# Attention beside experts: the first batch's q/k path, its stores in plain rows, and its tail steps each in a slot of their own

## The chip, the cores and the metric

One core of one Trainium2 chip runs the whole program. The metric is the device time of one execution in microseconds. Engines: TensorE (PE), VectorE (DVE), ScalarE (ACT), GpSimd (POOL) and SyncE (SP), which here only issues DMAs. Each engine works through its own instructions in order and waits on semaphores that the others raise.

## What is computed

Four batches of 1024 tokens with 1024 features go through an attention block and a mixture of experts, each followed by a layer norm and a residual sum:

```python
def attn(x):                       # 8 heads of 16 features
    qk = (x @ Wqk_w.T + Wqk_b).reshape(b, n, H, E, 2)
    v = (x @ Wv_w.T + Wv_b)
    attn = softmax(q @ k^T) / sqrt(128)
    return (attn @ v) @ Wo_w.T + Wo_b
def ffn(h):                        # 3 experts, top 2
    gate_scores = softmax([h, ratio of mean abs of text and vision rows] @ gate_w + gate_b)
    top_val, top_idx = top_k(gate_scores, 2)
    # experts of a whole batch are those of its first token; weights are per token
    out = sum_i top_val_i * (act_e(h @ w1[e] + b1[e]) @ w2[e] + b2[e])   # tanh, gelu, silu
x = x + layernorm(attn(layernorm(x)))
x = x + layernorm(ffn(layernorm(x)))
```

## The kernel before, in words

**Arithmetic.** Every product that needs more than half precision is made from two fp16 halves of each operand (a high half, and a low half that is the rest), in three passes over eight blocks of 128 features (`THREE`, `NPROD` = 24 matmuls of 512 columns). ScalarE writes a high half from PSUM, VectorE the low half as PSUM minus high half.

**Jobs.** A batch has two expert jobs, each of 16 groups of layer 1 (lines 969, 1123, 1415) and 16 groups of layer 2 (lines 980, 1434); in the code these are layer 0 and layer 1. A group takes three slots; a job takes 96, a batch `SLOTS` = 192. While the experts of batch b run, the attention of batch b + 1 is woven between their thirds. The first batch's attention has no expert beside it: it takes slots 0 to `FIRST` - 1.

**Slots.** There is no scheduler at run time. Each engine's program is one loop over the same slots K, and tables (`Plan`) say which step stands in which slot: `bare_plan()` for batch 0, `beside_plan()` for the others. A slot fixes only the order of instructions on each engine; how long it lasts is what the semaphores make of it. SyncE's loop is such an order too, with its waits: a DMA that waits for a result holds all later ones.

**The steps of a batch's attention**, by the names of their functions. `front_stats`, POOL's `finish_stats("x")`, `front_normal` (the x norm); `front_tile`, `front_high`, `front_low` (line 1225; x turned by PE and split). `qk_unit` on PE (line 773): four units (q and k, two halves of the tokens). ScalarE adds the bias and writes `qk32` in SBUF (line 1053); VectorE casts it into the high half (1251) and subtracts for the low half (1252). `store_qk` (line 440) writes both halves to HBM, `place_qk` (lines 455 to 459) reads them back, with the heads spread over partitions, into `qa` and `kz`. `v_unit` (line 789) makes v in eight units; in batch 0 all in one PSUM bank. `maxima` (PE line 814, VectorE 1270 and 1274): 64 products of the q and k halves, reduced to row maxima; the first `WIDE` of batch 0 take two banks at a time, the others half a bank pair each. After 16 of them `join_maxima`, `turn_maxima` (PE 831), a high and a low half, `store_maxima` (line 465) and `place_maxima` (line 475) put the maxima as two more rows under q, so that the score product (PE 846, 64 `PAIRS`) comes out less its maximum and ScalarE's exponential (line 1073) needs no bias. `values` (PE 860) multiplies by v, `copy_out`, `back` and `head_outputs` divide by the sums after each of four units of 16 pairs.

**The tail of a tile of 128 tokens**, eight a batch: `heads_tile` (890), its two halves, `output_tile` (PE 900), `y_tile` (VectorE 1314 and statistics), POOL's `finish_stats("y")`, ScalarE's norm (line 1028), POOL's `residual` (line 679), `x1_tile` statistics, POOL's `finish_stats("x1")`, ScalarE's norm of x1, `tail_tile` (PE turn, 915), `tail_high` (1108), `tail_low` (VectorE 1225), `tail_abs` (1111), `gate_tile` (924). After the eighth the sums, the gate and the order of the jobs (VectorE, ending with line 1384); then SyncE reads the order and loads the first weights (line 526). Tiles 0 to 3 need units 0 and 1 of the scores, tiles 4 to 7 all four.

**Splitting the weights.** The experts' weights lie in HBM as fp32. 48 pieces (`NSPLIT`; 24 for each layer) are loaded (line 501), split on POOL in three instructions (lines 692, 694, 696), and saved to `scr_w` (line 507), in a ring of four buffers. `SPLIT_SLOT` puts them into slots. At the slot of piece n SyncE saves piece n - 3 and loads piece n + 1. Layer 1 of job 0 waits for all 48 saves.

Of the kernel before, what the change touches and what calls it, by code (L numbers as in the profile page):

```python
# [6 lines left out]
ALU = mybir.AluOpType  # L7
# [25 lines left out]
FIRST = 121  # L33
# [16 lines left out]
WIDE = 24  # L50
# [3 lines left out]
class Plan:  # L54
# [63 lines left out]
def beside_plan(front, lags, qk, v, maxima, scores, heads, hlags, hidden, glags, sums, onward):  # L118

    return Plan(  # L120
# [3 lines left out]
        maxima={maxima + i: i for i in range(MAXIMA)}, join=table(maxima + 16 * u + 16 for u in range(UNITS)),  # L124
        scores={scores + i: i for i in range(PAIRS)}, values={scores + 2 * i + 2: i for i in range(STEPS)},
        copy={scores + 16 * u + 16: u for u in range(UNITS)}, heads=table(heads), project=moved(heads, hlags[0]),
        y_evac=moved(heads, hlags[1]), y_norm=moved(heads, hlags[2]), x1=moved(heads, hlags[3]), hnorm=table(hidden),
        hturn=moved(hidden, glags[0]), hsplit=moved(hidden, glags[1]), gate=moved(hidden, glags[2]), sums=sums,
        order=sums + 7, onward=onward)
# [3 lines left out]
BESIDE = beside_plan(front=(0, 3, 6, 9, 17, 20, 23, 26), lags=(1, 3, 3, 4), qk=(14, 15, 31, 32),  # L133
                     v={16: (0, 1), 17: (2, 3), 33: (4, 5), 34: (6, 7)}, maxima=38, scores=62,
# [7 lines left out]
SPLIT_SLOT = {(9, 10, 12)[n] if n < 3 else 13 + 16 * (n - 3) // 5 if n < 25 else 112 + 2 * (n - 25) if n < 28  # L142
              else FIRST + 1 + 2 * (n - 28): n for n in range(NSPLIT)}
# [8 lines left out]
def program(nc, io, scr, out, ctx):  # L152
# [34 lines left out]
    qk32 = at("qk32", [P, BANK], F32, r1 + 40 * kb)  # L187
# [89 lines left out]
    qk32_ready = sem("qk32_ready")  # L277
# [105 lines left out]
    def v_bank(b, u):  # L383
        return QKV[u % 2 if b else 0]
# [32 lines left out]
    def _(sp):  # L417
# [16 lines left out]
        def store_qk(b, n):  # L434
            half, m = QK_ORDER[n]
            sp.wait_ge(qk_split, b * 4 + n + 1)
            if b:
                sp.wait_ge(qk_placed[n], b * 64)
            for i in range(2):
                sp.dma_start(scr["qk"][m, :, i, :, half * BANK:(half + 1) * BANK], qks[:, 2 * m + i, :]  # L440
                             ).then_inc(qk_stored[n], 16)

        def place_qk(b, n):
# [6 lines left out]
            cols = slice(half * BANK, (half + 1) * BANK)  # L450
            for j in range(2):
                r = j * HR
                src = scr["qk"][m, j].rearrange("i (e hp) t -> (i e) hp t", hp=HP)[:, :, cols]
                if m == 0:
                    sp.dma_start(qa[r:r + 2 * E, :, cols], src).then_inc(qk_placed[n], 16)
                    sp.dma_start(qa[r + 2 * E:r + 3 * E, :, cols], src[0:E]).then_inc(qk_placed[n], 16)
                else:
                    sp.dma_start(kz[r:r + E, :, cols], src[0:E]).then_inc(qk_placed[n], 16)
                    sp.dma_start(kz[r + E:r + 3 * E, :, cols], src).then_inc(qk_placed[n], 16)

        def store_maxima(b, u):
# [200 lines left out]
    def _(pool):  # L662
# [43 lines left out]
        for K in range(NSLOT):  # L706
# [19 lines left out]
            if b is not None:  # L726
# [5 lines left out]
                if k in s.y_norm:  # L732
                    residual(b, s.y_norm[k])
                if k in s.y_evac:
                    finish_stats("y", b, s.y_evac[k])
                if k in s.x1:
                    finish_stats("x1", b, s.x1[k])
# [814 lines left out]
```

## Time and profile before

| | us |
|---|---|
| median of 3 runs (2122.19 to 2132.74) | 2127.01 |
| the profiled execution, its time | 2124.5 |
| its span, first to last instruction | 2122.8 |
| PE busy in the span | 1957.4 (92%) |
| VectorE, ScalarE, POOL busy | 974.0, 723.6, 495.7 |

The time of an execution is its span and 1.7 us around it. Busy shares are means over stages that are bound by different things; the rows below are cut by stage. In a timeline a row gives start and duration in us, engine, line, operation, tiles, and in brackets the idle time before it with its releaser. In a windows row "x24" counts instructions. SPq is SyncE issuing a DMA; its time is that of the issue, not of the transfer.

### The profile page before, as it was taken

What the parts mean: (1) busy time and instruction counts of PE and PEld (TensorE: products, weight loads), DVE (VectorE), ACT (ScalarE), POOL (GpSimd) and SP (SyncE); (2) the same over time, 40 slices, a digit from 0 to 9 for tenths busy, and PEclk for the clock granted to TensorE, in tenths of its full rate; (3) what the DMA queues carried; (4) which work ended last, traced back from release to release, by engine and by line L of the source; (5) the groups of instructions that cost most, each with busy time, mean ns of one, the idle gap of its engine ahead of it and who ended that gap; (6) DMA issues with size and microseconds to landing.
All of it is one profiled execution on the core that took longest, in us unless ns stands there. A gap on an engine that the chain in (4) does not pass through costs nothing.

```text
span 2122.8 us, 27086 instructions
## 1 busy us (share of the span) xinstructions
PE 1957.4 (92%) x10944; PEld 848.4 (40%) x10944; DVE 974.0 (46%) x1508; ACT 723.6 (34%) x876; POOL 495.7 (23%) x582
## 2 busy tenths in 40 slices
PE   5677567969999999999999999999999999999998
PEld 3311234423333454543333454543333454444443
DVE  7675553446533455346543355446543353122122
ACT  3056521213445443222445442222445342220211
POOL 7386465620002242000002252000002152000013
PEclk9789769989999999999999999999999999999999
DMA  5575276351121346221212346321212244212323
GB/s 177 191 259 171 78 270 211 124 218 62 69 88 72 131 159 230 101 85 51 80 71 90 110 159 229 124 85 50 70 66 105 100 169 143 116 60 80 123 83 131
DMA packets 92119, 264.87 MB, mean 125 GB/s; under 512 B 10064, under 2 KB 46160, under 8 KB 83280
## 3 DMA queue, kind: packets, MB, share of 16 engines
q1 hardware_dynamic: 91984, 263.06, 34.8%
q8 instruction: 86, 1.41, 0.3%
q14 instruction: 49, 0.40, 0.1%
HBM read 181.10 MB, written 81.92 MB: 124 GB/s over the span
## 4 chain that ended last, share of the span: by engine, by line
PE 78%; DVE 8%; DMA 5%; POOL 4%; ACT 2%; issue 2%; SPq 1%; POOLq 0%; DVEq 0%; ACTq 0%
PE ps L980 28%; PE ps L969 28%; PE ps L860 6%; PE ps L773 4%; PE ps L814 4%; PE ps L846 3%; DMA scr_qk<-qks 2%; POOL xres L679 1%; PE ps L900 1%; DVE mpart L1274 1%; PE ps L915 1%; PE ps L752 1%; PE ps L789 1%; DMA wring<-scr_w 1%; DVE ht L1225 1%
## 5 line engine op out<-in xcount | busy, mean ns | idle before, releaser
L980 PE MATMUL ps<-wring,hid 128*128 128x512 f16 x3072 | 704.9, 382 | 16.3 <-DMA wring<-scr_w 16.3
L969 PE MATMUL ps<-ht,wring 128*128 128x512 f16 x3072 | 697.0, 381 | 6.6 <-DMA wring<-scr_w 6.6
L980 PEld LDWEIGHTS ps<-wring,hid 128*128 128x128 f16 x3072 | 288.7, 98 | 403.5 <-issue 91.8
L969 PEld LDWEIGHTS ps<-ht,wring 128*128 128x128 f16 x3072 | 294.1, 98 | 381.9 <-issue 56.6
L1073 ACT ACTIVATE p<-ps 128x1024 f32<-128x1024 f32 x256 | 261.1, 1025 | 333.4 <-PE ps L846 332.8
L1270 DVE TENSOR_REDUCE mpart<-ps 128x2 f32<-128x1024 f32 x216 | 264.4, 1225 | 228.0 <-PE ps L814 227.2
L1415 DVE TENSOR_TENSOR hid<-act,hid 128x512 f16<-128x512 f32 x128 | 99.9, 780 | 371.9 <-ACT hid L1124 371.8
L1123 ACT ACTIVATE act<-ps,b 128x512 f32<-128x512 f32 x128 | 87.8, 686 | 365.4 <-PE ps L969 365.3
L666 POOL TENSOR_TENSOR vare_y<-mv_y,eps 128x1 f32<-128x1 f32 x32 | 6.1, 192 | 738.6 <-DVE mv_y L1219 738.6
L1434 DVE SCALAR_TENSOR_TENSOR zt<-ps,tvs,zt 128x512 f32<-128x512 f32 x128 | 95.3, 744 | 173.7 <-PE ps L980 173.7
L860 PE MATMUL ps<-p,v 128*32 128x512 f32 x1024 | 140.4, 621 | 0.5 <-ACT p L1073 0.5
L814 PE MATMUL ps<-kz,qa 48*128 48x512 f16 x512 | 111.8, 406 | 22.4 <-DVE mpart L1274 12.8
L666 POOL TENSOR_TENSOR vare_o<-mv_o,eps 128x1 f32<-128x1 f32 x32 | 6.1, 191 | 477.6 <-DVE mv_o L1443 477.6
L846 PE MATMUL ps<-qa,kz 50*128 50x512 f16 x512 | 105.8, 394 | 7.9 <-ACT p L1073 4.6
L773 PE MATMUL ps<-xt,wqkv 128*128 128x512 f16 x384 | 90.0, 392 | 12.7 <-DVE xt L1225 12.7
L1028 ACT ACTIVATE zt<-zt,shift_o,rstd_o 128x1024 f32<-128x1024 f32 x32 | 39.6, 1239 | 160.2 <-POOL shift_o L673 159.9
L1124 ACT ACTIVATE hid<-ps,b 128x512 f16<-128x512 f32 x128 | 87.5, 684 | 0.0
L814 PEld LDWEIGHTS ps<-kz,qa 48*128 48x128 f16 x512 | 26.4, 93 | 143.7 <-issue 68.3
L685 POOL TENSOR_TENSOR zt<-zt,x1b 128x1024 f32<-128x1024 f32 x32 | 76.0, 2375 | 31.6 <-ACT zt L1028 26.4
L752 PE MATMUL ps<-ident,xa 128*128 128x128 f32 x256 | 39.2, 306 | 32.2 <-DVE xa L1237 19.5
L679 POOL TENSOR_TENSOR xres<-y_a,xres 128x1024 f32<-128x1024 f32 x22 | 51.8, 2354 | 68.3 <-ACT y_a L1028 68.3
L1043 ACT ACTIVATE xt<-ps 128x1024 f16<-128x1024 f32 x32 | 32.5, 1020 | 95.3 <-PE ps L752 95.3
(140 smaller groups left out, 1614.5 us busy)
## 6 DMA issues: line engine op xcount, KB each, us to landing
wring<-scr_w SPq DMA_DIRECT2D x64, 1024.0 KB, 5.9
scr_w<-wso SPq DMA_DIRECT2D x36, 512.0 KB, 6.5
xa<-in_x SPq DMA_DIRECT2D x32, 512.0 KB, 5.9
xres<-in_x SPq DMA_DIRECT2D x32, 512.0 KB, 4.3
scr_x<-xres SPq DMA_DIRECT2D x32, 512.0 KB, 2.6
scr_z<-zt SPq DMA_DIRECT2D x32, 512.0 KB, 2.9
zt<-scr_z SPq DMA_DIRECT2D x32, 512.0 KB, 4.2
x1b<-scr_x SPq DMA_DIRECT2D x32, 512.0 KB, 4.0
```

Of the source, the lines that this page charges most:

```text
L773: last = pe.matmul(ps[:, qk_bank(b, n), :], wqkv[:, w, c, m * HD:(m + 1) * HD], x_half(b, half)[a][:, c, :], start=i == 0, stop=i == NPROD ...
L814: last = pe.matmul(ps[:, max_bank(b, i) + j, :], qa[rows, hp, qt * P:(qt + 1) * P], kz[rows, hp, kh * BANK:(kh + 1) * BANK], start=True, s ...
L846: last = pe.matmul(ps[:, score_bank(b, i) + j, :], kz[rows, hp, kt * P:(kt + 1) * P], qa[rows, hp, qh * BANK:(qh + 1) * BANK], start=True, ...
L860: last = pe.matmul(ps[32 * j:32 * (j + 1), O_BANK, :], v32[:, row:row + 32], probs_at(b, i)[:, j, :], start=kt == 0, stop=kt == TT - 1)
L969: last = pe.matmul(dst, wring[:, slot, c, w, f % 2 * P:(f % 2 + 1) * P], ht[a][:, c, half * BANK:(half + 1) * BANK], start=third == 0 and ...
L980: last = pe.matmul(dst, hid[a][:, c, t * P:(t + 1) * P], wring[:, 2 * dh:2 * dh + 2, c, w, :], start=c == 0 and i == 0, stop=c == DC - 1 a ...
L1073: nc.scalar.activation(probs_at(b, step)[:, 2 * pair:2 * pair + 2, :], ps[:, bank:bank + 2, :], ACT.Exp).then_inc(exp_done, 1)
L1123: nc.scalar.activation(act32[:, n % 2, :], ps[:, EXPERT[g % 2], :], func, bias=bias, scale=1.0 / WS)
L1124: nc.scalar.activation(hid[0][:, f, cols], ps[:, EXPERT[g % 2], :], func, bias=bias, scale=1.0 / WS).then_inc(act_done, 1)
L1270: nc.vector.reduce_max(mpart[:, kh, col:col + 5:4], ps[:, bank:bank + 2, :], AX.X).then_inc(max_free, 2)
L1415: nc.vector.tensor_tensor(hid[1][:, f, cols], act32[:, n % 2, :], hid[0][:, f, cols], ALU.subtract).then_inc(hid_done, 1)
L1434: ins = nc.vector.scalar_tensor_tensor(out=z, in0=ps[:, EXPERT[g % 2], :], scalar=tvs[:, col:col + 1], in1=z, op0=ALU.mult, op1=ALU.add)
```

## The change

All of it concerns the attention; the experts' groups are as they were.

- **q and k.** `qk32` is gone. ScalarE adds the bias in place in PSUM, then copies the bank to the high half; VectorE only subtracts, reading PSUM. The banks are free with `qk_split`, and the next products on them wait for that.
- **Rows.** `scr_qk` is [2, 2, 128, 1024]: a store is 128 rows on both sides. A place is six loads of 16 partitions instead of four. The maxima's store is two DMAs, and store and place stand in one slot.
- **v** in batch 0 takes banks 6 and 5 in turn; its units come one step (3 slots) earlier.
- **Order in a slot on PE**: the turn of the maxima stands ahead of the maxima of that slot.
- **Batch 0** has 237 slots for 121. Scores begin at slot 35 (37 before): 42 of them, one a slot, beside the maxima, then 22 at listed slots up to 139. Each step of a tile's tail (POOL's finishes, residual, halves, abs and others) has its own table. wo and the gate weights are split at slot 11 instead of 9.
- **Batches 1 to 3**: x statistics two slots later, norm and turn with a slot more after them, q/k and v 1 to 3 slots later, maxima and scores 2 slots later.
- **Split slots**: pieces 3 to 22 as before, 23 at slot 111, 24 to 26 at 217, 221 and 225, and 27 to 47 at `FIRST` + 1 + 15 (n - 27) // 8; before, 3 to 24 in the first 80 slots, 25 to 27 at 112, 114 and 116, and 28 to 47 at `FIRST` + 1 + 2 (n - 28).

```diff
-FIRST = 121
+FIRST = 237
-WIDE = 24
+WIDE = 22
...
-    first, last = 37, range(105, 109)
+    first = 35
+    pairs = (77, 79, 83, 84, 87, 89, 94, 97, 101, 102, 106, 107, 110, 114, 115, 120, 121, 126, 127, 134, 138, 139)
+    exps = (78, 81, 84, 87, 89, 91, 96, 99, 102, 104, 107, 109, 111, 116, 118, 122, 125, 129, 134, 137, 139, 141)
+    steps = (85, 90, 94, 103, 108, 122, 124, 129, 132, 140, 144)
...
-        maxima={13 + i: i for i in range(MAXIMA)}, join=table(29 + 16 * u for u in range(UNITS)),
-        scores={first + i: i for i in range(PAIRS)}, values={first + 2 * i + 3: i for i in range(STEPS)},
-        copy={first + 16 * u + 17: u for u in range(UNITS)},
-        heads=table((78, 81, 84, 90, *last)), project=table((79, 82, 85, 91, *moved(last, 1))),
-        y_evac=table((79, 82, 85, 91, *moved(last, 1))), y_norm=table((81, 84, 87, 93, *moved(last, 2))),
-        x1=table((83, 86, 89, 95, *moved(last, 3))), hnorm=table((85, 88, 91, 97, *moved(last, 4))),
-        hturn=table((87, 92, 94, 103, *moved(last, 4))), hsplit=table((88, 93, 95, 104, *moved(last, 5))),
-        gate=table((106, 107, 108, 109, *moved(last, 6))), sums=115, order=119, onward=119)
+        maxima={13 + i: i for i in range(MAXIMA)}, join=table((29, 45, 61, 77)),
+        mturn=table((30, 46, 62, 78)), mlow=table((31, 47, 63, 83)),
+        mstore=table((31, 47, 63, 83)),
+        scores=table((*range(first, first + 42), *pairs)), exps=table((*range(first, first + 42), *exps)),
+        values=table((*range(first + 3, first + 42, 2), 77, *steps)),
+        copy=table((52, 68, 101, 146)), back=table((53, 69, 116, 148)),
+        hout=table((54, 70, 120, 150)), heads=table((77, 88, 105, 128, 152, 153, 166, 184)),
+        heads_high=table((77, 93, 106, 131, 154, 157, 169, 187)), heads_low=table((78, 94, 110, 132, 155, 159, 175, 187)),
+        project=table((80, 98, 111, 135, 158, 163, 177, 189)), y_evac=table((84, 101, 114, 138, 161, 169, 181, 194)),
+        y_fin=table((90, 107, 120, 144, 167, 177, 189, 201)), y_norm=table((94, 127, 132, 147, 170, 180, 191, 203)),
+        resid=table((97, 130, 135, 150, 172, 184, 195, 206)), x1=table((107, 135, 144, 156, 178, 189, 200, 211)),
+        x1_fin=table((110, 139, 147, 159, 181, 192, 204, 215)), hnorm=table((114, 144, 158, 162, 184, 196, 206, 217)),
+        hturn=table((117, 146, 161, 171, 187, 199, 210, 220)), hhigh=table((120, 150, 164, 173, 189, 201, 215, 223)),
+        hlow=table((123, 152, 167, 176, 192, 204, 218, 225)), habs=table((152, 155, 166, 175, 194, 209, 213, 225)),
+        gate=table((154, 167, 173, 180, 195, 206, 222, 228)), sums=231, order=235, onward=235)
...
-BESIDE = beside_plan(front=(0, 3, 6, 9, 17, 20, 23, 26), lags=(1, 3, 3, 4), qk=(14, 15, 31, 32),
-                     v={16: (0, 1), 17: (2, 3), 33: (4, 5), 34: (6, 7)}, maxima=38, scores=62,
+BESIDE = beside_plan(front=(2, 5, 8, 11, 18, 21, 24, 27), lags=(2, 4, 4, 5), qk=(17, 18, 33, 34),
+                     v={19: (0, 1), 20: (2, 3), 35: (4, 5), 36: (6, 7)}, maxima=40, scores=64,
...
-        return QKV[u % 2 if b else 0]
+        return QKV[u % 2] if b else (6, 5)[u % 2]
...
             for i in range(2):
-                sp.dma_start(scr["qk"][m, :, i, :, half * BANK:(half + 1) * BANK], qks[:, 2 * m + i, :]
+                sp.dma_start(scr["qk"][m, i, :, half * BANK:(half + 1) * BANK], qks[:, 2 * m + i, :]
                              ).then_inc(qk_stored[n], 16)
...
             for j in range(2):
-                r = j * HR
-                src = scr["qk"][m, j].rearrange("i (e hp) t -> (i e) hp t", hp=HP)[:, :, cols]
-                if m == 0:
-                    sp.dma_start(qa[r:r + 2 * E, :, cols], src).then_inc(qk_placed[n], 16)
-                    sp.dma_start(qa[r + 2 * E:r + 3 * E, :, cols], src[0:E]).then_inc(qk_placed[n], 16)
-                else:
...
+                for slot in range(3):
+                    r = j * HR + slot * E
+                    dst, i = (qa, slot % 2) if m == 0 else (kz, slot // 2)
+                    sp.dma_start(dst[r:r + E, :, cols], src[i, j][:, :, cols]).then_inc(qk_placed[n], 16)
...
-                if k - 2 in s.join:
-                    store_maxima(b, s.join[k - 2])
-                if k - 3 in s.join:
-                    place_maxima(b, s.join[k - 3])
+                if k in s.mstore:
+                    store_maxima(b, s.mstore[k])
+                    place_maxima(b, s.mstore[k])
...
-            nc.scalar.activation(qk32[:], ps[:, qk_bank(b, n), :], ACT.Identity, bias=bqk[:, m:m + 1],
-                                 scale=1.0 / WS).then_inc(qk32_ready, 1)
+            nc.scalar.activation(bank, bank, ACT.Identity, bias=bqk[:, m:m + 1], scale=1.0 / WS).then_inc(qk_whole, 1)
+            act.wait_ge(qk_whole, b * 4 + n + 1)
+            nc.scalar.activation(qks[:, 2 * m, :], bank, ACT.Copy).then_inc(qk_high, 1)
...
-            link(nc.vector.tensor_copy(qks[:, 2 * m, :], qk32[:]))
-            nc.vector.tensor_tensor(qks[:, 2 * m + 1, :], qk32[:], qks[:, 2 * m, :], ALU.subtract
+            dve.wait_ge(qk_high, b * 4 + n + 1)
+            nc.vector.tensor_tensor(qks[:, 2 * m + 1, :], ps[:, qk_bank(b, n), :], qks[:, 2 * m, :], ALU.subtract
                                     ).then_inc(qk_split, 1)
...
-                if b == 0 and k == 9:
+                if b == 0 and k == 11:
```

## Rows read from the trace of the kernel before

**Rows 1.** Windows: us, each engine's busy time, granted clock, DMA share, GB/s.

```profile
58.00:108.00 50.00, 33.84 (x234) 18.15 (x231) 34.09 (x37) 0.96 (x2) 22.11 (x16) 0.71 0.52 178
...
108.00:175.00 67.00, 53.91 (x308) 10.49 (x308) 50.35 (x90) 40.37 (x43) 55.92 (x42) 0.91 0.81 281
...
175.00:233.00 58.00, 41.17 (x222) 11.78 (x223) 24.25 (x46) 41.55 (x50) 27.77 (x35) 0.82 0.27 91
...
233.00:282.60 49.60, 21.30 (x266) 16.61 (x266) 31.28 (x78) 20.74 (x28) 29.78 (x37) 0.67 0.37 139
...
290.00:460.00 170.00, 132.03 (x756) 67.07 (x755) 68.48 (x78) 30.77 (x44) 93.00 (x73) 0.90 0.60 213
...
475.00:2122.00 1647.00, 1626.52 (x8931) 698.11 (x8930) 712.88 (x1109) 563.87 (x686) 226.73 (x328) 1.00 0.30 106
```

**Rows 2.** Waits of PE, 290 to 470 us: total, times, longest.

```profile
PE ps L752 <- DVE xa L1237: 19.5, 4, 14.0
PE ps L980 <- DMA wring<-scr_w: 16.3, 1, 16.3
```

**Rows 3.** SyncE's timeline: a q/k store and a maxima store, and what follows each.

```profile
854.34 1.14 SPq L440 DMA_DIRECT2D scr_qk<-qks  x2
862.19 0.63 SPq L455 DMA_DIRECT2D qa<-scr_qk  x1
...
128.85 0.33 SPq L465 DMA_DIRECT2D scr_m<-ms  x1
130.20 1.24 SPq L475 DMA_DIRECT2D qa<-scr_m  x2
```

**Rows 4.** Windows, while that q/k store lands.

```profile
855.50:862.00 6.50, 6.50 (x48) 3.56 (x47) 1.12 (x2) 0.69 (x1) 0.00 (x0) 1.00 0.13 40
```

**Rows 5.** The page's DMA issues: count, KB each, us to landing.

```profile
scr_x<-xres SPq DMA_DIRECT2D x32, 512.0 KB, 2.6
```

**Rows 6.** Timeline of PE: the first score product.

```profile
108.21 0.61 PE L846 MATMUL ps<-qa,kz 50*128 50x512 f16 x2 [3.34 <-DMA qa<-scr_m]
```

**Rows 7.** Chain of waits, first 110 us: start, us, what.

```profile
38.92 1.46 DVE wo L1212
...
47.68 7.46 PE ps L773 x24
...
57.64 10.46 DMA scr_qk<-qks
...
98.26 7.23 DMA scr_m<-ms
```

**Rows 8.** Groups of DVE: 58 to 108 us, then 108 to 175 us.

```profile
L1270 DVE TENSOR_REDUCE mpart<-ps 128x2 f32<-128x1024 f32 x24 | 29.1, 1221 | 15.5 <-PE ps L814 15.5
...
L1274 DVE TENSOR_REDUCE mpart<-ps 128x1 f32<-128x512 f32 x76 | 47.8, 684 | 17.4 <-PE ps L814 16.9
```

**Rows 9.** Groups of ACT, then one of DVE, 175 to 282.6 us.

```profile
L1073 ACT ACTIVATE p<-ps 128x1024 f32<-128x1024 f32 x26 | 26.0, 1027 | 8.3 <-PE ps L846 8.3
L1028 ACT ACTIVATE xn<-xres,shift_x,rstd_x 128x1024 f32<-128x1024 f32 x8 | 10.0, 1247 | 0.0
...
L1225 DVE TENSOR_TENSOR ht<-ps,ht 128x1024 f16<-128x1024 f32 x8 | 9.8, 1224 | 19.3 <-ACT ht L1108 19.3
```

**Rows 10.** Timeline of DVE, last four tiles of the first batch.

```profile
249.21 0.64 DVE L1217 BATCH_NORM_STATS2 stats_x<-xres 128x6 f32<-128x512 f32 x1
...
272.80 1.22 DVE L1225 TENSOR_TENSOR ht<-ps,ht 128x1024 f16<-128x1024 f32 x1 [3.18 <-ACT ht L1108]
...
282.44 0.16 DVE L1384 CAST jobs<-jt 1x2 int32<-1x2 f32 x1
```

**Rows 11.** Chain of waits, 360 to 462 us.

```profile
371.44 1.54 DVE xa L1237
...
424.08 6.15 DMA wst<-in_w
...
460.02 4.00 PE ps L980 x9
```

More of the change, by code:

```diff
@@ L66 @@
     join: dict
+    mturn: dict
+    mlow: dict
+    mstore: dict
     scores: dict
+    exps: dict
     values: dict
     copy: dict
+    back: dict
+    hout: dict
     heads: dict
+    heads_high: dict
+    heads_low: dict
     project: dict
     y_evac: dict
+    y_fin: dict
     y_norm: dict
+    resid: dict
     x1: dict
+    x1_fin: dict
     hnorm: dict
     hturn: dict
-    hsplit: dict
+    hhigh: dict
+    hlow: dict
+    habs: dict
     gate: dict
@@ L118, in beside_plan @@
 def beside_plan(front, lags, qk, v, maxima, scores, heads, hlags, hidden, glags, sums, onward):
+    joins = [maxima + 16 * u + 16 for u in range(UNITS)]
+    copies = [scores + 16 * u + 16 for u in range(UNITS)]
+    pairs = {scores + i: i for i in range(PAIRS)}
     return Plan(
@@ L123, in beside_plan @@
         v={k: tuple((u, 0, NPROD) for u in us) for k, us in v.items()}, v_evac=v,
[L124 to L129, printed above, removed]
+        maxima={maxima + i: i for i in range(MAXIMA)}, join=table(joins), mturn=moved(joins, 1), mlow=moved(joins, 2),
+        mstore=moved(joins, 3), scores=pairs, exps=pairs, values={scores + 2 * i + 2: i for i in range(STEPS)},
+        copy=table(copies), back=moved(copies, 1), hout=moved(copies, 2), heads=table(heads),
+        heads_high=table(heads), heads_low=table(heads), project=moved(heads, hlags[0]), y_evac=moved(heads, hlags[1]),
+        y_fin=moved(heads, hlags[1]), y_norm=moved(heads, hlags[2]), resid=moved(heads, hlags[2]),
+        x1=moved(heads, hlags[3]), x1_fin=moved(heads, hlags[3]), hnorm=table(hidden), hturn=moved(hidden, glags[0]),
+        hhigh=moved(hidden, glags[1]), hlow=moved(hidden, glags[1]), habs=moved(hidden, glags[1]),
+        gate=moved(hidden, glags[2]), sums=sums, order=sums + 7, onward=onward)
 BARE = bare_plan()
-BESIDE = beside_plan(front=(0, 3, 6, 9, 17, 20, 23, 26), lags=(1, 3, 3, 4), qk=(14, 15, 31, 32),
-                     v={16: (0, 1), 17: (2, 3), 33: (4, 5), 34: (6, 7)}, maxima=38, scores=62,
+BESIDE = beside_plan(front=(2, 5, 8, 11, 18, 21, 24, 27), lags=(2, 4, 4, 5), qk=(17, 18, 33, 34),
+                     v={19: (0, 1), 20: (2, 3), 35: (4, 5), 36: (6, 7)}, maxima=40, scores=64,
                      heads=(103, 110, 117, 124, 147, 151, 155, 159), hlags=(2, 3, 5, 6),
@@ L464, in store_maxima @@
                 sp.wait_ge(m_placed[u], b * 32)
-            sp.dma_start(scr["m"][u].rearrange("i r n -> r i n"), ms[0:16, u % 2, :, :]).then_inc(m_stored[u], 16)
+            for i in range(2):
+                sp.dma_start(scr["m"][u, i], ms[0:16, u % 2, i, :]).then_inc(m_stored[u], 16)
         def place_maxima(b, u):
             qh, g = u // 2, u % 2
-            sp.wait_ge(m_stored[u], (b + 1) * 16)
+            sp.wait_ge(m_stored[u], (b + 1) * 32)
             if b:
@@ L731, in _ @@
                     nc.gpsimd.tensor_scalar(wqkv[:, 0], wqkv_raw[:], WS, 1.0, ALU.mult, ALU.mult).then_inc(w_high, 1)
[L732 to L737, printed above, removed]
+                if k in s.resid:
+                    residual(b, s.resid[k])
+                if k in s.y_fin:
+                    finish_stats("y", b, s.y_fin[k])
+                if k in s.x1_fin:
+                    finish_stats("x1", b, s.x1_fin[k])
             if K in SPLIT_SLOT:
@@ L823, in turn_maxima @@
             if u == 0:
-                pe.wait_ge(qk32_ready, (b + 1) * 4)
+                pe.wait_ge(qk_split, (b + 1) * 4)
                 if b:
@@ L841, in scores @@
                 pe.wait_ge(exp_done, i - 1)
+            if b == 0 and i == 0:
+                pe.wait_ge(v_done, TT)
             if b == 0 and i == 1:
@@ L1006, in _ @@
                 values(b, s.values[k])
-            if k - 1 in s.copy:
-                back(b, s.copy[k - 1])
+            if k in s.back:
+                back(b, s.back[k])
             if k in s.heads:
```

94 lines of the change are left out of this document (46 added, 48 removed).

## The prediction

> **What bounds the kernel now.** I read the stages first [rows 1]. From 475 us on TensorE (PE) is busy 1626.5 of 1647 us at full clock, and the edit changes none of its matmuls there. So whatever moves lies ahead of 460 us: the first batch with no expert beside it (to 282.4 us, when the job order is written), and layer 0 of the first job (290 to 460 us), where PE is busy 132 of 170 us. PE's waits in that second stretch are two: 19.5 us for normalised x tiles, 16.3 us for the weights of layer 1 [rows 2]. Then the chain of waits, to see what those and the early stages wait on, and SyncE's timeline, for its in-order queue is in the chain again and again.
>
> The queue shows the main thing. A q or k store is two DMAs of 128 KB; in a quiet stretch they are issued at 854.34 and the loads that wait for them go out at 862.19: 7.85 us, 6.7 after the last issue [rows 3]. Meanwhile the 16 DMA engines are 0.13 busy at 40 GB/s [rows 4]: two of sixteen. The destination's outermost dimension is 2 (`scr["qk"][m, :, i]`). The maxima's store, outer dimension 16, lands 1.35 us after its issue [rows 3]. Four such stores a batch hold everything behind them in SyncE's queue: split saves and loads, place loads, x loads.
>
> **Plain rows.** The store is written as 128 rows on both sides. If the outer dimension is the cause, the landing falls from 6.7 us to between 1.35 (the small store) and 2.7 us (an x1 store of 512 KB lands in 2.6, [rows 5]); I take 2.6, nearest in kind. Each place gets six loads for four: 2 x 0.6 us more issue. Net 2.9 us a store less on SyncE, 11 a batch. The Trainium skill, DMA: Bandwidth & Descriptors, "Why a DMA increments its semaphore by 16 and not by 1", says that the engines used are the largest number up to 16 that divides the slowest dimension of both sides; by that rule 2 engines become 16, and the trace agrees (0.13). The maxima's store becomes two issues, +0.35 us, four times a batch, on the path only in batch 0.
>
> **To the first score (108.2 us now, [rows 6]).** Three waits stand in the chain [rows 7]. (a) VectorE splits wo and the gate weights (38.9 to 45.4) ahead of the low halves of x tiles 6 and 7, and the second half's q/k starts at 47.68. Moved behind them, and with the cast gone to ScalarE, those low halves end near 40.3: 7.4 us earlier. (b) Stores 0 and 1 land faster: the first maxima needs place 1, now 54.0 + 2.7. Store 0 at 32, place to 39, store 1 lands 42.5, place to 46.2, landed 48.9; v 0 and 1 in two banks don't wait. First maxima near 49.5 instead of 58. (c) Store 2 queues behind 2 MB of saved weights, landing near 56, place landed 62.6, so maxima 8 starts about 63 against 72.6. From there 15 reduces of 1.22 us with half as much again in idle and v work [rows 8] bring maxima 15 at 74 and its low half at 79. SyncE then has three split saves and loads ahead of the maxima's store, so 3 MB in the queue; two pairs cost it 7.2 us before [rows 7], three cost 9 to 10: landed 89, placed 92, **first score 92.5: -15.7 us**. If DMA is less in the way, -20; if PE is at half clock there (it was at 0.71, [rows 1]), -8.
>
> **Maxima beside scores.** The loop is untouched: VectorE 2 x 0.68 us a maxima, waiting 17.4 us for PE in 67 [rows 8]; 1.71 us a slot (68.6 us over 40 slots). Scores begin two slots sooner after the maxima, so 42 slots run so: **+3.4 us**. The turn ahead of the maxima gains at most 0.4 us four times. Scores 16 and 32 now come four slots (6.8 us) after the low half instead of six; the store, its landing, the place and its landing take 5.2, so this hides unless a split's transfer is ahead: 0 to 4 us, I take 0.
>
> **The tail (176.8 to 282.4, 105.6 us).** Now 24 pairs are woven with tiles 0 to 3 in fixed slots, and ScalarE is busy 41.6 of 58 us, DVE 24.3 [rows 1]: nobody is full, all wait for one another. ScalarE waits 8.3 us for PE before exps, VectorE 19.3 us for high halves [rows 9]. After: 22 exps x 1.03 = 22.6, and the steps that the table puts before slot 146 (4 head halves, 3 y and 2 x1 normalisations of 1.25, a high half, a copy) 9: 31.6 us of ScalarE [rows 9]. At 88% that is 36 us against 56; at the old 72% it is 44, at 100% 32. Copy, turn and divide: 3 us. Then the last four tiles: before 40 us. The residuals' loop (POOL 2.35, its finish 1.0, ScalarE 1.25) keeps its 4.9 us a tile. But x1 statistics of tile 4 ran at 249.21, after y 6, though the residual was done at 246.4; so four turns came late and in line, the last low half at 272.80, the order at 282.44 [rows 10]. With x1 ahead, the last turn follows its residual, some 4.6 us sooner; but the rest of tiles 1 to 3 (11 us of ScalarE) moves in here. I take 38 (34 to 44). Gate and sums 9, unchanged. Sum 86: **-19.6 us** (-8 to -28).
>
> **Layer 0 of job 0 (170 us).** After the gate, 7.4 us to the first expert matmul stay. POOL's split waits for its load, the load stands behind place 1 in SyncE's queue, and the x statistics stand behind that split: normalised x at 371.44, PE idle 14 us of the 19.5 [rows 2, 11]. The new slots put the load of that split ahead of the store and faster stores shorten the rest: the 14 us go; the other 5.5 stay. At the end the last loads stood behind two stores and two places: wst loaded 424.1, POOL, save, and 12.5 us after issue the weights, PE at 460.02 [rows 11]. New: two stores 4.1 us faster each, less 2.4 of issue, and the slots leave one split rather than three behind the last store: about 37 us from the second q/k product to layer 1, against 33 of PE work left: 4 us of idle for 16.3. With 2 us of clock recovered: **-28 us** (-12 to -36). One split more lies in this stretch (21 for 20), 4.3 us on POOL, hidden by the 42 us that it idles for wst now.
>
> **The rest.** Each q/k bank is freed after ScalarE 0.69 (in place in PSUM) + 0.60 (the copy of osb is this shape) and VectorE 0.69, with gaps 2.4 us, where 0.9 was enough; the next user, the second v of the next slot, comes an expert third (1.8) and a v product (1.4) later: hidden by 0.8. If PSUM in place cost double, or an expert evacuation stood ahead, it is up to 1.5 us, six times: +9 at worst, -2 at best (VectorE is 0.9 us lighter a unit); taken 0. VectorE's subtraction was 2.5 us in two of batch 0's, beside POOL; from PSUM between 0.6 and 2.5, taken 0.7. The shift of batches 1 to 3 by two slots moves work that PE covers.
>
> **Sum.** 2124.5 (this execution, 1.7 us outside its span; the median of the three is 2127.0, 0.1% more, which I leave) - 15.7 + 3.4 - 19.6 - 28 = 2064.6. I say **2064**.
>
> **The rivals.** *Forecast, 0.60.*
> *The tail does not tighten (0.17).* The tiles interlock in other places, as before at 72% of ScalarE: 44 + 3 + 44 + 9 = 100, 14 more, and some stall of scores 16 and 32: 2064 + 17 = 2081. For it: no engine was full, and slots fix an order, not a time. Against: the idle has names in the rows, and the order changes exactly there.
> *Stores stay slow (0.06)*, the change doesn't do what it says: 1 KB pieces, not the outer dimension, set 6.7 us. Then 4 us a store come back, plus the issues: +8 to the first score, +4 in the first stall, +11 at the last weights: 2087. [Rows 4] speak against it.
> *All goes better (0.13):* the first score at 88, tail 76, layer 0 PE-bound at 134: 2042.
> *Slower (0.02): PE's clock.* Spreading PE thinly over the scores and tail leaves it at 1.2 GHz. It was granted 0.91 and 0.82 from 108 to 233 us with 53.9 and 41.2 us busy [rows 1]: 82.8 us of work at full clock, 165.6 at half, and with 15 us of waits 181 where I count 108. +73: 2137, 0.6% slower. It decides only if the granted clock is near 0.5 all through this stretch; at 0.8 it costs nothing more. It fell to 0.67 only where PE was busy 43%. The Trainium skill, TensorE: Matmul & The Clock Gate, Part 1, has the clock throttled by default and released by activity, which is this rival's ground.
> The last 0.02 is an unforeseen stall of 40 us and more, ending within 0.5% of before.
>
> **Numbers.** 0.5% of this kernel (10.6 us) is about what a measurement can tell from no change. Faster by more 0.96, within 0.02, slower 0.02. The terms' own bounds give 2046 to 2083 around the forecast; to hold eight in ten I take in most of both neighbours: 2040 to 2086.
>
> **What would show it.** A q or k store landing in under 3.5 us at a DMA share far over 0.13; first maxima near 50 and first score near 92; order written near 250; no 14 us idle before a front turn after it; PE's wait for layer 1 weights under 8 us; from there to the end 1663 us, as now. Wrong if the store still takes 7.8 us, if the gate comes after 262, or if the stretch behind layer 1's start grows by over 10 us through v products waiting for `qk_split`.

## The result, and the profile after

The changed kernel takes 2062.74 us (median of four, 2058.18 to 2064.74) beside 2124.6 us for the kernel before: a ratio of 0.9702, 95% interval 0.9666 to 0.9738. Forecast were 2064 and 2040 to 2086. Its profiled execution took 2063.17 us with a span of 2061.5, against 2124.5 and 2122.8.

The windows of the changed kernel, cut at its own events: first half-bank maxima, first score, the rise of the clock, last maximum, order written, first expert matmul, layer 1's start; then what is behind it. Columns as in [rows 1].

```profile
49.00:88.20 39.20, 23.13 (x208) 11.91 (x206) 28.55 (x33) 1.54 (x3) 20.40 (x15) 0.86 0.64 218
88.20:115.00 26.80, 25.36 (x91) 3.50 (x91) 14.76 (x24) 12.34 (x13) 25.61 (x19) 0.50 0.65 230
115.00:163.90 48.90, 38.53 (x247) 7.98 (x245) 39.55 (x74) 31.02 (x33) 32.72 (x24) 1.00 0.69 238
163.90:248.10 84.20, 53.73 (x467) 26.77 (x463) 58.91 (x119) 58.56 (x75) 56.40 (x72) 0.80 0.40 144
248.10:255.80 7.70, 0.58 (x3) 0.53 (x4) 4.03 (x20) 1.28 (x1) 0.74 (x2) 0.50 0.67 202
255.80:398.80 143.00, 128.29 (x752) 65.52 (x753) 62.66 (x73) 33.46 (x48) 94.26 (x74) 0.97 0.73 261
420.00:2061.00 1641.00, 1617.57 (x8904) 694.77 (x8902) 706.75 (x1096) 569.63 (x694) 227.56 (x328) 0.99 0.29 106
```

The same cuts in both profiled executions give the terms of the sum (the last maximum of the kernel before starts at 176.91, 0.1 us behind the recorded cut at 176.8):

| stretch | before, us | after, us | measured | predicted |
|---|---|---|---|---|
| to the first score | 108.2 | 88.2 | -20.0 | -15.7 |
| maxima beside scores, to the last maximum | 68.7 | 75.7 | +7.0 | +3.4 |
| tail, to the order written | 105.5 | 84.2 | -21.3 | -19.6 |
| to the first expert matmul | 7.4 | 7.7 | +0.3 | 0 |
| layer 0 of job 0 | 170.1 | 143.0 | -27.1 | -28 |
| from there to the end | 1662.8 | 1662.7 | -0.1 | 0 |
| sum | | | -61.2 | -60 |

The stores, in SyncE's timeline. First one in layer 0, then the third and fourth of batch 0 and the first store of maxima, each with the place that waits for it:

```profile
306.05 0.81 SPq L468 DMA_DIRECT2D scr_qk<-qks  x2
308.26 3.80 SPq L484 DMA_DIRECT2D qa<-scr_qk  x6
...
48.14 1.62 SPq L468 DMA_DIRECT2D scr_qk<-qks  x2
54.10 3.73 SPq L484 DMA_DIRECT2D kz<-scr_qk  x6
...
62.91 2.16 SPq L468 DMA_DIRECT2D scr_qk<-qks  x2
69.88 3.90 SPq L484 DMA_DIRECT2D qa<-scr_qk  x6
...
79.07 1.57 SPq L491 DMA_DIRECT2D scr_m<-ms  x2
85.53 1.36 SPq L501 DMA_DIRECT2D qa<-scr_m  x2
```

In the first pair 1.4 us lie between the last issue and the place, where it was 6.7 [rows 3]; I had taken 2.6. The other three went out behind 2 to 3 MB of weights and let the place go 4.3, 4.8 and 4.9 us after their last issue: a fast store still waits its turn in the DMA queue.

The waits of PE from 240 to 470 us (total, times, longest) hold the two of [rows 2], both shorter. The first matmul's wait for its weights is as before (6.9 us for 6.6), and the wait for the order is longer (10.1 us for 5.0), as the gate is:

```profile
PE ps L962 <- DVE jobs L1411: 10.1, 1, 10.1
PE ps L777 <- DVE xa L1269: 8.0, 3, 3.8
PE ps L996 <- DMA wring<-scr_w: 6.9, 1, 6.9
PE ps L1007 <- DMA wring<-scr_w: 6.7, 1, 6.7
```

### The profile page after: what moved, and what is told of

Same layout as the page of the kernel before. It is cut to its first block, busy times and chain, and to the rows that moved or that the text cites. A ratio compares the mean times of both kernels' runs of the same rounds, so it can differ in the third digit from the quotient of the medians.

```text
span 2061.5 us, 27120 instructions
## 1 busy us (share of the span) xinstructions
PE 1939.9 (94%) x10944; PEld 839.1 (41%) x10944; DVE 962.3 (47%) x1494; ACT 733.5 (36%) x892; POOL 494.4 (24%) x582
## 4 chain that ended last, share of the span: by engine, by line
PE 79%; DVE 7%; POOL 4%; DMA 4%; ACT 2%; issue 2%; SPq 2%; POOLq 0%; DVEq 0%; ACTq 0%
PE ps L996 29%; PE ps L1007 28%; PE ps L887 6%; PE ps L839 4%; PE ps L798 4%; PE ps L873 3%; POOL xres L704 1%; PE ps L927 1%; PE ps L814 1%; DVE mpart L1301 1%; DMA wst<-in_w 1%; PE ps L942 1%; PE ps L777 1%; DVE mpart L1297 1%; DMA scr_qk<-qks 1%
## 5 line engine op out<-in xcount | busy, mean ns | idle before, releaser
L996 PEld LDWEIGHTS ps<-ht,wring 128*128 128x128 f16 x3072 | 293.7, 98 | 383.2 <-issue 57.5
L704 POOL TENSOR_TENSOR xres<-y_a,xres 128x1024 f32<-128x1024 f32 x22 | 51.7, 2351 | 75.7 <-ACT y_a L1055 75.7
L1301 DVE TENSOR_REDUCE mpart<-ps 128x1 f32<-128x512 f32 x84 | 53.1, 684 | 28.1 <-PE ps L839 27.3
L1257 DVE TENSOR_TENSOR xt<-ps,xt 128x1024 f16<-128x1024 f32 x32 | 38.9, 1218 | 46.3 <-ACT xt L1070 46.3
```

What stands on the lines that cost most here:

```text
L996: last = pe.matmul(dst, wring[:, slot, c, w, f % 2 * P:(f % 2 + 1) * P], ht[a][:, c, half * BANK:(half + 1) * BANK], start=third == 0 and ...
```

## A slot at half clock

PE's timeline, at the first score and a few slots later:

```profile
88.20 0.61 PE L873 MATMUL ps<-qa,kz 50*128 50x512 f16 x2 [8.72 <-DMA qa<-scr_m]
...
96.23 1.20 PE L839 MATMUL ps<-kz,qa 48*128 48x512 f16 x2 [0.35 <-DVE mpart L1301]
96.83 1.03 PE L873 MATMUL ps<-qa,kz 50*128 50x512 f16 x2
97.78 1.93 PE L887 MATMUL ps<-p,v 128*32 128x512 f32 x8
99.65 0.61 PE L839 MATMUL ps<-kz,qa 48*128 48x512 f16 x2
100.05 0.64 PE L873 MATMUL ps<-qa,kz 50*128 50x512 f16 x2
101.04 1.20 PE L839 MATMUL ps<-kz,qa 48*128 48x512 f16 x2 [0.35 <-DVE mpart L1301]
```

Two slots take 4.81 us (96.23 to 101.04), 2.4 each, with one gap of 0.35 us. PE is the bound here: 25.36 us busy of 26.8, granted clock 0.50, the level of 1.2 GHz. At 115 us the clock rises to 2.4 GHz and PE turns slack: 38.5 busy of 48.9. Before, the half-clock stretch ran from 108.2 to 120. So the change reached the scores earlier and then ran 15 us longer at half clock. The wait ahead of the first score is 8.72 us where it was 3.34 [rows 6], but its length is not what sets the stretch: e5, below, waits 1.12 us there and is at 0.50 for the same 26.6 us (82.9 to 109.5).

## The gate beside POOL's pieces

VectorE's timeline in the gate of the changed kernel:

```profile
235.50 2.10 DVE L1361 TENSOR_TENSOR parts<-gs 128x1 f32<-128x1 f32 x1
...
238.86 0.87 DVE L1370 SCALAR_TENSOR_TENSOR gbase<-gw_ratio,gs,gate_b 128x3 f32<-128x3 f32 x1
...
240.19 1.77 DVE L1378 TENSOR_TENSOR lg<-lg,g 128x24 f32<-128x24 f32 x1
...
243.00 3.28 DVE L1390 TENSOR_TENSOR jt<-sc 1x1 f32<-1x1 f32 x6
...
248.08 0.16 DVE L1411 CAST jobs<-jt 1x2 int32<-1x2 f32 x1
```

and POOL's beside it, splitting pieces 25 to 27:

```profile
235.47 2.12 POOL L721 TENSOR_TENSOR wso<-wst,wso 128x1024 f16<-128x1024 f32 x1
...
238.68 1.04 POOL L719 TENSOR_SCALAR wst_more<-wst_more 128x1024 f32<-128x1024 f32 x1
239.81 2.12 POOL L721 TENSOR_TENSOR wso<-wst_more,wso 128x1024 f16<-128x1024 f32 x1
...
244.15 2.12 POOL L721 TENSOR_TENSOR wso_more<-wst_more,wso_more 128x1024 f16<-128x1024 f32 x1
```

Add start and length: each slow VectorE instruction ends with a POOL instruction, at 237.6, 239.7, 241.9 and 246.3. They work on one to 24 elements a partition. Where POOL is idle (e9, below) they take 0.15 to 0.22 us each, and the six `jt` products 0.49 together. From the last low half's end (234.6) to the order it is 13.5 us, where it was 8.4; one such collision, also 2.10 us, stood in the gate before, too. The Trainium skill, SBUF — State Buffer, "SBUF: two separate sides", says that VectorE with two SBUF inputs and GpSimd hold one port pair in turn, each for its whole instruction. The trace agrees, to 0.03 us, for these VectorE instructions of at most 24 elements a partition; the ones with a single input between them (lines 1365, 1366, 1384) took 0.16 to 0.18 us beside POOL.

## The experiments

Times are medians; the four columns on the right are us in the one profiled execution, and "last max" is the start of the last `mrow` of batch 0.

| kernel | time, us | ratio to before | first score | last max | order | layer 1 starts |
|---|---|---|---|---|---|---|
| before | 2124.6 to 2126.4 | | 108.2 | 176.9 | 282.4 | 460.0 |
| changed | 2062.7 | 0.9702 [0.9666, 0.9738] | 88.2 | 163.9 | 248.1 | 398.8 |
| e1 two outer | 2103.2 | 0.9886 [0.9858, 0.9915] | 107.2 | 193.4 | 278.2 | 453.4 |
| e2 rows only | 2104.2 | 0.9898 [0.9868, 0.9928] | 100.6 | 171.2 | 276.6 | 439.6 |
| e3 old tail | 2080.8 | 0.9787 [0.9759, 0.9815] | 88.4 | 158.6 | 263.0 | 414.3 |
| e4 old beside | 2073.6 | 0.9738 [0.9707, 0.9769] | 88.3 | 170.2 | 255.2 | 415.2 |
| e5 m first | 2055.2 | 0.9659 [0.9639, 0.9679] | 82.9 | 158.5 | 242.6 | 393.2 |
| e6 warm | 2059.3 | 0.9675 [0.9654, 0.9696] | 90.4 | 157.9 | 241.3 | 395.2 |
| e7 off gate | 2056.3 | 0.9671 [0.9649, 0.9693] | 87.6 | 158.7 | 243.8 | 388.1 |
| e8 all three | 2047.3 | 0.9632 [0.9605, 0.9659] | 83.6 | 151.1 | 239.0 | 383.2 |
| e9 behind gate | 2051.7 | 0.9669 [0.9629, 0.9708] | 85.3 | 152.7 | 229.3 | 389.8 |
| e10 one at 217 | 2054.0 | 0.9657 [0.9626, 0.9687] | 83.3 | 159.7 | 238.8 | 394.7 |
| e11 old front | 2066.4 | 0.9717 [0.9685, 0.9748] | 93.3 | 165.9 | 249.9 | 404.2 |
| e12 x1 late | 2066.6 | 0.9716 [0.9685, 0.9747] | 88.0 | 162.1 | 248.8 | 402.6 |

### e1 and e2: the rows and the rest

e1 is the changed kernel with the old outer dimension of `scr_qk`; the six loads of a place stay.

```diff
-scr["qk"][m, i, :, half * BANK:(half + 1) * BANK], qks[:, 2 * m + i, :]
+scr["qk"][m, :, i, :, half * BANK:(half + 1) * BANK], qks[:, 2 * m + i, :]
```

> The changed kernel with the q/k stores' destination back to an outermost dimension of 2 (the layout of before); everything else, the six place loads and all slots too, as changed. Theory (the outer dimension sets the landing): 6 to 7 us from a store's last issue to the first place load instead of 1.4 to 2.5, DMA share 0.13 in a quiet stretch; first maxima near 57 instead of 49, first score near 97 instead of 88, weights of layer 1 late by 13 to 17 us instead of 7; 2083 us in all (2076 to 2090), ratio to the kernel before 0.980. Rival (1 KB pieces set the landing, and the slots gave the gain): no store changes its time, 2062 us, ratio 0.970.

e2 is the kernel before with nothing but the new layout and the six loads.

> The kernel before with the new scratch layout alone: stores in 128 plain rows, six place loads. Theory (a store holds SyncE's queue 7.7 us, and that is a third or more of the gain): first maxima near 56, first score 6 to 9 us sooner, the 14 us wait for a normalised x tile down to 5 to 8, layer 1 weights waited for 8 to 11 us instead of 16: 2124 - 7 - 7 - 7 = about 2103 us (2095 to 2110), ratio 0.990. Rival (the queue's waits are hidden anyway while the slots stay): within 5 us of the kernel before.

SyncE's timeline of e1, first store and place:

```profile
31.92 1.22 SPq L468 DMA_DIRECT2D scr_qk<-qks  x2
39.68 3.83 SPq L484 DMA_DIRECT2D qa<-scr_qk  x6
```

6.5 us after the last issue, with the same bytes in the same 1 KB pieces. The outer dimension is the cause, as the rule that the prediction cites has it, and "stores stay slow" by the piece size is dead. e2's total is as expected, and so are its waits (6.4 us at most for an x tile, 10.0 for the weights); its first maxima, expected near 56 us, came at 58.9, no earlier than before (58.1). e1's total is not: 2103 where 2083 was expected, so taking the rows away costs 40 us, twice what adding them alone gives. Its third and fourth store, which go out behind weights, took 10.7 and 8.7 us where the changed kernel's took 4.3 and 4.8, and the first score, expected near 97 us, came at 107.2. The four kernels side by side (us):

| | neither | rows alone (e2) | rest alone (e1) | both |
|---|---|---|---|---|
| median | 2126.1 | 2104.2 | 2103.2 | 2062.7 |
| first score | 108.2 | 100.6 | 107.2 | 88.2 |
| tail | 105.5 | 105.5 | 84.8 | 84.2 |
| layer 0 of job 0 | 170.1 | 155.6 | 167.8 | 143.0 |

The tail adds up; the other two do not. To the first score rows alone give 7.6, the rest alone 1.0, both 20.0; in layer 0 14.5, 2.3 and 27.1. The rest is worth 1.0 and 2.3 us with slow stores, and 12.4 and 12.6 us with fast ones. Which part of the rest the fast stores need, these two runs don't say; e11 and e4 take parts of it away. The waits of PE in e1, 240 to 470 us, are those of before [rows 2]:

```profile
PE ps L777 <- DVE xa L1269: 19.2, 3, 13.6
PE ps L1007 <- DMA wring<-scr_w: 16.3, 1, 16.3
```

Some of e1's surplus in its profiled execution (2117.55, the longest of its five, 14 us over their median) is the clock: 0.50 from 100 us to 167.8, in this row of its windows too.

```profile
150.00:160.00 10.00, 9.29 (x36) 1.12 (x32) 6.67 (x15) 4.23 (x5) 9.58 (x9) 0.50 1.04 375
```

### e3 and e12: the tail

e3 gives batch 0 its old tail tables (`FIRST` 121, one slot for a tile's steps), e12 only moves the steps behind x1 of three tiles later:

```diff
-x1=table((107, 135, 144, 156, 178, 189, 200, 211))
+x1=table((107, 135, 144, 156, 182, 195, 200, 211))
...
-hturn=table((117, 146, 161, 171, 187, 199, 210, 220))
+hturn=table((117, 146, 161, 171, 194, 207, 212, 220))
```

> The changed kernel with batch 0's slots from 77 on as before: a pair a slot, tail steps of a tile in the shared slots of the old table, 121 slots; the front, the stores, v in two banks and batches 1 to 3 as changed. Theory (the old places interlock the tiles): from the last half-bank maximum to the order of the jobs 100 to 106 us instead of 84, 2063 + 19 = 2082 us (2076 to 2088), ratio 0.980. Rival (the tail is bound by ScalarE's and POOL's work, not by the places): under 5 us more, 2066.

> The changed kernel with the steps behind x1 of token tiles 4 and 5 moved 6 to 9 slots later, near where they stood before the change, and with tile 6 for 4. Theory (each tile's steps are paced by the slots that they stand at, and the last tile's by ScalarE's copy and the chain behind it): the last low half and the gate move by no more than 2 us, total 2064 (2060 to 2067). Rival (the tail is bound by DVE's and ScalarE's work, so work moved late is added at the end): the last low half 4 to 6 us later, total 2067 to 2070.

e3's tail is 104.4 us against 84.2: the tables, with split pieces 23 to 26 that move along with the slots, are the 20 us, and the total follows. In e12 the last low half ends 76.2 us after the last maximum instead of 70.7, so the rival is right on the place that it names: the late steps cost 5.5, near the 4.6 that the prediction gave to that step. The gate then takes 10.5 us for 13.5, because POOL's last piece ends 3.3 us ahead of the order and not 1.8, so the order comes 86.6 us after the last maximum for 84.2. The total is 3.9 more, inside the theory's range (2060 to 2067), and the intervals overlap. In the profiled executions most of the surplus is not the tail's 2.4 us: layer 0, which e12 leaves alone, takes 146.7 us for 143.0, 2.4 of them in PE's busy time at a granted clock of 0.95 for 0.97.

### e4: the slots beside the experts

The changed kernel with the old `BESIDE` slots and the old split slots behind `FIRST`.

> The changed kernel with batches 1 to 3 at the slots of before (x statistics at 0, lags 1, 3, 3, 4, q/k at 14, maxima at 38) and split pieces 28 to 47 at every second slot. Theory of the prediction (the slots, not the stores, take the 14 us wait away, by putting a split's load ahead of the store): a wait of 5 to 10 us for a normalised x tile is back, layer 1 weights waited for 8 to 12 us instead of 6.7: layer 0 of job 0 takes 151 to 156 us instead of 143, 2072 us in all (2066 to 2077), ratio 0.975. Rival (faster stores alone were enough): layer 0 within 3 us of 143, 2063.

The total is as expected, but not by the waits that were expected. Layer 0 of job 0 takes 152.8 us for 143.0, near e2's 155.6. PE's wait for x tiles only grows from 8.0 to 9.3 (the longest 4.5), that for weights from 6.7 to 7.7, and the wait of 14 us does not return. Of the 9.8 us 5.3 are PE's busy time, 133.6 us at a granted clock of 0.94 for 128.3 at 0.97; that leaves some 4.5 us for the old slots, in small waits. What else this execution (2077.19) has over the changed kernel's is the clock too, which rose at 131 us, not at 115. No execution of e4 is as short as the longest of the changed kernel (2068.7 against 2064.7), but the intervals of the ratios overlap.

### e11: the front's own edits

The changed kernel with one v bank in batch 0 and wo split at slot 9.

> The changed kernel with one v bank in job 0 and the gate and output weights split at slot 9, both as before the change. Theory (the front's edits are mostly covered by the wait for scr_m of 8.7 us ahead of the first score): first half-bank maximum at 54 to 58 us rather than 49.2, first score at 88 to 93 rather than 88.2, total 2066 (2062 to 2070). Rival (the front is bound by its first steps): first score at 96 or later, total 2071 or more.

First maxima at 56.86 for 49.15 us, 7.7 later; first score 5.1 later, with PE's wait at 5.14 for 8.72; total +3.7, and the intervals overlap. At the maxima the edits are worth what the prediction gave them, and two thirds of it at the first score, more than the expectation's "mostly covered". Behind that the profiled executions don't measure them: e11's half-clock stretch is 17.1 us for 26.6, so that the order is only 1.8 us late, and its layer 0 takes 146.9 us for 143.0, with PE busy 131.7 us at 0.94.

### e5 to e7: three things that the changed kernel leaves

e5 keeps the split pieces out of the way of the first store of maxima, e6 keeps PE busy ahead of the first score with 66 turns of the identity into a bank that is free then, e7 puts four pieces (23 to 26) at slots 84 to 140 among the tail's first steps, where one stood, one ahead of the gate for three, and 20 behind it for 21.

```diff
-13 + 16 * (n - 3) // 5 if n < 23
+13 + 3 * (n - 3) if n < 6 else 31 + 42 * (n - 6) // 16 if n < 23            # e5
...
+for _ in range(66): pe.transpose(ps[:, O_BANK, 0:P], ident[:], ident[:])    # e6
...
-111 if n == 23 else 217 + 4 * (n - 24) if n < 27 else FIRST + 1 + 15 * (n - 27) // 8
+(84, 98, 111, 140, 217)[n - 23] if n < 28 else FIRST + 1 + 15 * (n - 28) // 8   # e7
```

> The changed kernel with split pieces 6 to 22 at slots 31 to 73 instead of 22 to 73, so that SyncE issues the first maxima's store before three saves and loads. Theory (that store waits in the DMA queues behind 3 MB): it lands 1 to 2 us after its issue instead of 5, first score near 83 instead of 88, PE's wait 3 instead of 8.7 us; 4 to 6 us less, and up to 8 more where the shorter wait spares the half-rate stretch after it: 2055 us (2048 to 2060), ratio 0.967. Rival (POOL's splits are the bound of what follows, so that a later start of pieces 6 to 8 comes back at the weights of layer 1): 2062 us or more.

> The changed kernel with 66 needless 128 x 128 transposes on PE, into a free bank, between the last maxima before the first score and the wait for the placed maxima (some 9 us of PE work): they change no result. Theory of the clock (PE's idle wait drops the clock to 1.2 GHz, and the loop behind it, with PE 93% busy at that rate, takes 12 to 50 us to get 2.4 GHz back): granted clock 1.00 from 90 us on, 1.65 us a slot at once instead of 2.4, and even if the first score comes 1 us later, 6 to 9 us less: 2055 us (2052 to 2059), and a smaller spread between runs. Rival (the half rate there is paid by nobody, since DVE and ScalarE set the loop): 2062 us or a microsecond more.

> The changed kernel with split pieces 23 to 27 at slots 84, 98, 111, 140 and 217 and pieces 28 to 47 from the first expert slot on at 15/8 slots. Theory (VectorE's tiny gate operations wait beside POOL's splits, 13.6 us where they took 8.5 before; and one split fewer behind the last q/k store): from the last low half to the order of the jobs 9 us instead of 13.6, layer 1 weights waited for 2 to 4 us instead of 6.7; 2055 us (2050 to 2060), ratio 0.967. Rival (the pieces now delay POOL's statistics and residuals in the tail by as much): tail 4 us longer, 2062.

e5: the store of maxima no longer stands behind 3 MB; PE waits 1.12 us for it, not 8.72, and 5.3 of the 7.6 reach the first score, 5.5 the order. The up to 8 us that a shorter wait was to spare in the half-clock stretch did not come: from the first score to the last maximum it takes 75.7 us, as the changed kernel does. e6 in its windows:

```profile
80.00:90.00 10.00, 9.95 (x66) 9.52 (x67) 2.31 (x3) 0.00 (x0) 9.51 (x8) 0.71 0.68 222
90.00:100.00 10.00, 7.67 (x48) 1.70 (x46) 7.30 (x12) 6.95 (x7) 9.67 (x7) 1.00 1.04 380
```

The clock is full from 90 us on, and from the first score (90.42) to the last maximum (157.86) it takes 67.4 us where it took 75.7: the half clock cost 8.3. The scores start 2.2 us late for the turns, the order comes 6.8 sooner, and the total only 3.4 (just outside the range expected), since layer 0 takes 146.5 for 143.0: the wait for weights is 7.9 for 6.7, and PE is busy 130.5 us at 0.94 for 128.3 at 0.97. The smaller spread did not show (6.0 us between five executions, 6.6 between the changed kernel's four). By the totals alone e6 and the changed kernel can't be told apart (their intervals overlap); the trace decides here.

e7: from the last low half to the order 8.4 us, the six `jt` products in 0.49 us, the wait for layer 1's weights 0.6 for 6.7. Its rival is half right: with pieces among its steps the tail to the last low half takes 76.7 us for 70.7.

### e8 to e10: together, and where POOL's pieces belong

e8 is e5, e6 (24 turns) and e7 in one. e9 has no piece between slot 111 and the gate, e10 one at 217.

```diff
+111 if n < 24 else FIRST + 1 + 35 * (n - 24) // 23                          # e9
+(111, 217)[n - 23] if n < 25 else FIRST + 1 + 35 * (n - 25) // 22           # e10
```

> All three together, with 24 transposes (3.3 us of PE work at full rate). If the three theories hold and don't overlap but in the first wait: 5 (store) + 8 (clock) + 7 (gate, weights) = 20 us less than the changed kernel: 2043 us (2038 to 2050), ratio 0.962. If only one of them holds, 2055.

> The run before this one with piece 23 of the split weights at slot 111 and pieces 24 to 47 all behind the gate. Theory (POOL's pieces cost the tail where they stand in it, nothing where POOL is idle): the tail from the last half-bank maximum to the last low half falls from 79.4 to about 71 us, the gate stays at 8.5, and layer 0 of job 0 takes the four more pieces beside its work, no longer than 145 us from the order to the first matmul of layer 1: 2040 (2034 to 2046). Rival (24 pieces behind the gate are too many for POOL): the wait for layer 1's weights comes back with 5 to 13 us, and the total is 2045 to 2053.

> As the run with all of 24 to 47 behind the gate, but with piece 24 at slot 217. Theory: within 2 us of that run, 2041. Rival (a piece at 217 is in the way of the gate): the gate takes 10 us or more, 2044.

e8, 2047.3 us, is 15.5 better than the changed kernel; the three alone gave 7.5, 3.4 and 6.4, and 20 was expected of them. In e9 the tail to the last low half is the 70.6 us expected, and the gate is shorter than expected, 6.0:

```profile
225.88 0.18 DVE L1381 TENSOR_TENSOR lg<-lg,g 128x24 f32<-128x24 f32 x1
...
227.02 0.49 DVE L1393 TENSOR_TENSOR jt<-sc 1x1 f32<-1x1 f32 x6
...
229.32 0.16 DVE L1414 CAST jobs<-jt 1x2 int32<-1x2 f32 x1
```

That is 9.7 us sooner than e8 at the order. Layer 0 gives back more: 153.1 us for 136.7. Waits of PE in e9, 240 to 470 us:

```profile
PE ps L778 <- DVE xa L1272: 16.4, 6, 4.0
```

6.5 in e8; the other 6.3 us are PE's busy time, 136.5 us at 0.93 for 130.2 at 0.96. So its theory (2040) fell and the rival's range (2045 to 2053) holds it, but by another wait than the rival named: not layer 1's weights (0.2 us) but the front of batch 1. In POOL's timeline its statistics (256.8, 267.0 and 277.2 us) stand between the pieces, and POOL waits 5.1 and 8.3 us for the loads of two pieces ahead of them; no run moves only those. e10's gate takes 8.4 us, not 10; its layer 0 148.5. Its profiled execution (2059.02) was at full clock for the first 3.5 us of the scores and at half clock from 86.8 to 114.1 us, with the same 24 turns ahead of the scores that the profiled executions of e8 and e9 had, which were at full clock there. e8 to e10 lie within 7 us and their intervals overlap: which of them is best is open. All three medians are below the changed kernel's; only e8's interval (0.9605 to 0.9659) is clear of the changed kernel's (0.9666 to 0.9738).

## Why the prediction was right

The three gains came where the prediction put them, and near its sizes. That the total is 1.3 us off is in part luck: the first two terms are off by 4.3 us down and 3.6 us up, and inside the tail two errors cancel as well.

**Right as worked out.** The landing of the stores by the outer dimension (e1); the terms of tail and layer 0, 2 us and 1 us off; nothing changed behind layer 1's start, where the later freeing of q/k banks cost nothing (no wait of PE on `qk_split`). In place in PSUM ScalarE took 0.66 us, the copy 0.60 and the subtraction 0.69, in batch 0, too. First maxima at 49.15 (49.5), first score at 88.2 (92.5), order at 248 (250). The first maxima, though, did not wait for place 1, as the prediction has it: the last load of that place was issued by 44.6 us, and PE's last wait ahead of the maxima was 0.97 us for VectorE's copy of v, behind the split of wo. It took both sides: 58.9 us with fast stores alone (e2), 57.0 with slow stores and the rest (e1), 56.9 with one v bank and the old split slot (e11).

**To the first score, 4.3 us better than said.** Maxima 8 to 15 were through sooner, with their low half at 76.4 for 79, and store and place took 11.8 us rather than 13.5. The queue had the three pairs that the prediction put into it, and passed them sooner. The prediction's step from maxima 8 (63 us) to 15 (74 us) doesn't follow from its "15 reduces", which would take 18 us without any idle time; eight reduces were left there, and they took 11.5 us, from 60.8 to 72.3.

**Maxima beside scores, mis-sized: +7.0 for +3.4.** The prediction carried over 1.71 us a slot, a mean over 12 us at half clock and 57 at full. Warm it is 67.4 / 42 = 1.61 (e6, e8, e9), cold 2.4. With 26.8 us cold for 12 the slots make 76, and 75.7 was measured; e4, cold for 42.6 us, makes 82 by the same sum, and 81.9 was measured. "At 0.8 it costs nothing more", said of the rival on PE's clock, was wrong: a mean clock hides a stretch in which PE is the bound. The rival's mechanism was there at 8 us, not 73.

**The tail, two errors that cancel.** Pairs and tiles took 31 us for 36 (ScalarE 29.5 busy of 31.5, 94% and not 88), divide to last low half 37 for 38; "gate and sums 9, unchanged" was 13.5. The step had counted VectorE's and ScalarE's work there and not that the new slots put two and a half of POOL's pieces beside it. e9 shows the gate by itself at 6.0.

**Layer 0, right in sum.** The wait for x tiles fell to 8.0 (5.5 predicted), that for weights to 6.7 (4): 21.1 for 26. The clock gave more, PE being busy 128.3 us for 132.1. The prediction gave the end of the 14 us wait to the new slots, and that step had the wrong cause. The longest wait for an x tile is 13.6 us with the new slots and slow stores (e1), 6.4 with fast stores alone (e2), 4.5 with the rest as changed and the old slots (e4), and 3.8 with everything: the stores took it away. For the stage as a whole the table of four shows that neither side has the gain alone. (One reading of [rows 11] was loose: 424.1 us is when the load of `wst` was issued; it landed at 430.2.)

What stays open: why the clock rises 7 us after the first score in e3 (at 95.7), 27 us after it in the changed kernel and 61 us after it in e1, from the same loop. No run here tells that apart.

## What to carry to other kernels

A queue that is worked in order turns one slow transfer into a delay of everything behind it: look for a store whose wait is long while the DMA engines are idle, and look at the outermost dimension of both of its sides (2 was slow here, 128 rows fast). Parts of such a change must be priced together, since the fast stores alone gave 22 us here, the rest alone 23, and both together 63. Price a stage by what one iteration takes at either clock, not by its mean, and keep instructions of GpSimd out of a chain of small VectorE instructions with two inputs in SBUF.

## What the runs showed that I had not expected

- A loop in which PE is 93 to 96% busy stayed at half clock for 7 us (e3) to 61 us (e1) from the first score on. With 66 idle turns ahead of it it was at full clock from its start (e6); with 24 it was in e8 and e9, while in e10 it fell to half 3.5 us after its start. Each of these is one profiled execution. The Trainium skill, TensorE: Matmul & The Clock Gate, Part 1, has activity release the clock; here a PE-bound loop did not do so for up to 61 us, and the clock was full behind 66 back-to-back turns. Executions with a higher mean clock were the faster ones: 0.979 at 2049.88 us and 0.970 at 2061.72 in e7.
- A VectorE instruction of one element a partition took up to 2.1 us beside GpSimd. Two and a half pieces of POOL's beside the gate cost 7.5 us (13.5 for the 6.0 of e9).
